# Sharing the table writes of the last two token groups between the sync engine and ScalarE

## What was changed

The eight writes of a group are split. The sync engine sends those of experts 0 to 3, and ScalarE sends those of experts 4 to 7, in the same step of the pipeline, behind its work on the normalized tokens. Both engines wait for the table, and both wait until all eight writes of the group before have landed.

```diff
             g = filed(t, 14)
             if g is not None:
-                routing.write(sp, g)
+                routing.write(sp, g, range(0, E // 2))
...
                 ins.then_inc(x_ready, 1)
+            g = filed(t, 14)
+            if g is not None:
+                routing.write(act, g, range(E // 2, E))
             e = expert(t, 5)
...
-    def write(self, sp, g):
+    def write(self, eng, g, whose):
 
         h = g - FILED
-        sp.wait_ge(self.table_ready, h + 1)
-        wait(sp, self.written, 16 * E * h)
-        for e in range(E):
-            row = sp.value_load(self.base_i[0:1, g % 2, e:e + 1], min_val=0, max_val=(E - 1) * ECAP + G * C)
-            sp.dma_start(self.tab_dram[bass.ds(row, SPAN), :].rearrange("(h l) w -> h (l w)", l=RUN),
+        eng.wait_ge(self.table_ready, h + 1)
+        wait(eng, self.written, 16 * E * h)
+        for e in whose:
+            row = eng.value_load(self.base_i[0:1, g % 2, e:e + 1], min_val=0, max_val=(E - 1) * ECAP + G * C)
+            eng.dma_start(self.tab_dram[bass.ds(row, SPAN), :].rearrange("(h l) w -> h (l w)", l=RUN),
                          self.table[RUNS * e:RUNS * e + RUNS, g % 2, :, :].rearrange("p l w -> p (l w)")).then_inc(self.written, 16)
```

## The program it belongs to

```python
probs = jax.nn.softmax(logits, axis=-1)
gate, idx = jax.lax.top_k(probs, TOP_K)              # TOP_K = 2, 8 experts
mask = jax.nn.one_hot(idx_kf, E, dtype=jnp.int32)
prio = jnp.cumsum(mask, axis=1) * mask - 1           # place of a token in its expert's queue
...
h = jax.nn.relu(jnp.einsum('egcd,edf->egcf', expert_in, wi))
expert_out = jnp.einsum('egcf,efd->egcd', h, wo)
out = jnp.einsum('gsec,egcd->gsd', combine, expert_out)
```

## The kernel as it stood

| | before |
|---|---|
| median of 3 runs | 1552.02 us (1550.24 to 1552.66) |
| the profiled execution: its time / its span | 1552.16 us / 1550.5 us |
| TensorE / VectorE / ScalarE / GpSimd busy | 94% / 71% / 62% / 73% |
| ScalarE idle before its first work of the expert stage | 28.6 us |
| first piece of the chain of waits in the expert stage | at 510.75 us |
| TensorE idle before its first work of the expert stage | 21.8 us, to 520.64 us |
| sync engine's wait for the last table writes to land | 0.7 us |
| table write, issue to landing (min / median / max) | 1.3 / 1.3 / 1.7 us |

### One profiled run, no edit

The page is one execution under the profiler, slowest core; times in us unless marked ns, Lnnn a source line. Parts: engine busy times, 40 slices in busy tenths (PEclk is TensorE's granted clock), DMA queues, the critical chain, the costliest instruction groups (busy, mean ns, idle before and its releaser), DMA issues.

```text
span 1550.5 us, 30886 instructions
## 1 busy us (share of the span) xinstructions
PE 1455.9 (94%) x9278; PEld 1411.6 (91%) x9278; DVE 1102.9 (71%) x3112; ACT 963.1 (62%) x2133; POOL 1137.6 (73%) x907
## 2 busy tenths in 40 slices
PE   5899999899991599999999999999999999999996
PEld 5799898799981599999999999999999999999996
DVE  3589999789887476767666666666666667676764
ACT  1578888678771366666666666656565656565663
POOL 2127777677776388878888888878888888887885
PEclk9899999999995699999999999999999999999998
DMA  1356886344533244454544444445444445444443
GB/s 41 117 142 127 147 146 132 79 92 92 96 77 66 65 94 105 94 105 95 105 96 103 101 97 105 94 99 101 106 91 107 93 106 96 104 95 104 94 104 49
DMA packets 171975, 153.64 MB, mean 99 GB/s; under 512 B 56498, under 2 KB 148529, under 8 KB 171810
## 3 DMA queue, kind: packets, MB, share of 16 engines
q0 software_dynamic: 60160, 63.58, 25.9%
q1 hardware_dynamic: 111650, 88.08, 22.1%
HBM read 56.90 MB, written 58.49 MB: 74 GB/s over the span
## 4 chain that ended last, share of the span: by engine, by line
PE 66%; issue 0%; DMA 0%; POOL 0%; SPq 0%; DVE 0%; ACT 0%; POOLq 0%
PE ps_hid L1421 31%; PE ps_y L1432 21%; PE ps_y L1434 9%; PE ps_xT L1406 4%; POOL out L1320 0%; DMA xrow<-normalized_tokens,tab 0%; DMA tab<-slot_table 0%; SPq L1289 0%; SPq L1286 0%; DVE xmain_lo L1364 0%; SPq L1294 0%; ACT xmain_hi L1329 0%; DVE xrest_lo L1365 0%; SPq L1284 0%; DVE yrow L1393 0%
## 5 line engine op out<-in xcount | busy, mean ns | idle before, releaser
L1320 POOL DMA_INDIRECT out<-yrow,tab x276 | 438.2, 1588 | 124.2 <-issue 106.8
L1432 PE MATMUL ps_y<-wout,hid_hi 128*128 128x384 f32 x1656 | 483.4, 362 | 0.0
L1308 POOL DMA_INDIRECT xrow<-normalized_tokens,tab x276 | 385.1, 1395 | 100.8 <-issue 73.2
L1385 DVE SCALAR_TENSOR_TENSOR hid_lo<-ps_hid,hid_hi 128x384 fp32r<-128x384 f32 x552 | 307.7, 557 | 197.6 <-ACT hid_hi L1350 197.6
L1434 PE MATMUL ps_y<-wout,hid_lo 128*128 128x192 f32 x1656 | 414.6, 250 | 0.0
L1350 ACT ACTIVATE hid_hi<-ps_hid 128x384 fp32r<-128x384 f32 x552 | 271.3, 491 | 221.9 <-PE ps_hid L1421 221.8
L1434 PEld LDWEIGHTS ps_y<-wout,hid_lo 128*128 128x128 f32 x1656 | 316.4, 191 | 0.0
L1432 PEld LDWEIGHTS ps_y<-wout,hid_hi 128*128 128x128 f32 x1656 | 311.0, 188 | 0.0
L1033 POOL DMA_INDIRECT slot_table<-entry,idx x224 | 224.4, 1002 | 68.8 <-issue 65.9
L1358 ACT ACTIVATE yrow<-ps_y,tab 128x192 f32<-128x192 f32 x276 | 116.3, 421 | 160.4 <-PE ps_y L1434 159.0
L1421 PE MATMUL ps_hid<-xmain_hi,wmain_hi 128*128 128x384 f32 x552 | 187.7, 340 | 2.1 <-DVE xrest_lo L1365 2.1
(11 more groups left out here) (285 smaller groups left out, 2703.4 us busy)
## 6 DMA issues: line engine op xcount, KB each, us to landing
wrest<-wi_rest_all SPq DMA_DIRECT2D x92, 384.0 KB, 3.0
out<-h SPq DMA_DIRECT2D x64, 192.0 KB, 4.6
normalized_tokens<-xn SPq DMA_DIRECT2D x64, 192.0 KB
p<-in_x SPq DMA_DIRECT2D x127, 64.0 KB
wo_all<-in_L_ffn_wo SPq DMA_DIRECT2D x8, 576.0 KB
xrow<-normalized_tokens,tab POOLq DMA_INDIRECT x276, 3.3
out<-yrow,tab POOLq DMA_INDIRECT x276, 3.6
normalized_tokens<-xn SPq DMA_DIRECT2D x64, 64.0 KB
```

What stands on the lines that cost most here:

```text
L1308: pool.indirect_dma_start(xrow[:, b % 3, j, :], None, xs_dram, bass.IndirectOffsetOnAxis(ap=tab[:, b % 4, j, 0:1].bitcast(I32), axis=0), b ...
L1320: pool.indirect_dma_start(out, bass.IndirectOffsetOnAxis(ap=tab[:, b % 4, j, 0:1].bitcast(I32), axis=0), yrow[:, b % 2, j, :], None, bound ...
L1385: dve.scalar_tensor_tensor(hid[1][:, f, :], ps_h[:, f % 3, 0:TB], 0.0, hid[0][:, f, :].bitcast(F32), ALU.max, ALU.subtract).then_inc(h_lo, 1)
L1432: pe.matmul(ps_y[:, j, 0:2 * D], slots_f[0], wout[:, b % 2, f, :, :].rearrange("p h d -> p (h d)"), start=(f == 0), stop=False)
```

## Expected

The prediction took the sync engine's queue to bound the time between the stages; the first table read moves from 511.54 to 507.1 us, 4.4 us, with everything behind it, giving 1547.7 us, 8 times in 10 between 1546.2 and 1550.0.

## On the chip

Run time stayed within half a per cent, down by 0.21%.

The changed kernel takes 1548.31 us (median of 22 runs, 1546.63 to 1554.03) where the kernel before takes 1551.95 us (22 runs, 1550.24 to 1555.36). The ratio is 0.9979, with a 95% interval of 0.9973 to 0.9985: 3.3 us less, and between 2.3 and 4.2 us by the interval. The profiled execution took 1546.81 us, with a span of 1545.1 us.

A forecast was written before the change was run, and what follows sets the result against it.

The forecast's parts named there:

- faster by over 0.2%: Whole kernel: the case of a gain above 0.2% (3.1 us), given a chance of 0.77.
- That ScalarE would keep pace: Table writes at the first stage's end: ScalarE issues its four at the sync engine's pace, 1.13 us each.
- The way to the other side: Stage's end: a ScalarE write costs 3.4 us, its four end near 514, about 1556.5 us; slower had chance 0.04.
- That VectorE would come last: Stage's end: VectorE's block lists, ending at 506.16 us, come last, so the first table read starts at about 507.1.
- the meeting of the engines behind VectorE's last instruction: Stage's end: 0.1 us from VectorE's end at 506.16 to the meeting, then 0.79 us to the first table read.
- The first write: Last group's table writes: the first is issued at about 500.9 us instead of 501.08, no longer straight from late token stores.
- That the group before gains nothing: Table writes of the group before the last: sharing them gains nothing, since they had slack.
- That everything behind moves along: After the first table read: landing, gather and TensorE's work move 4.4 us with it; TensorE, gapless 550 to 1530, returns nothing.
- The low clock: TensorE in the first block: its clock, 0.72 of full, follows its start, counted as unchanged within half a microsecond.

## Looking back

### Why the prediction was right

The forecast was 1547.7 us, with a range of 1546.2 to 1550.0, and faster by over 0.2% as the likeliest case; measured were 1548.31 us and a ratio of 0.9979 (0.9973 to 0.9985). The way and the mechanism were right. The gain was somewhat smaller than the forecast 4.3 us (1552.0 to 1547.7): 3.3 by the ratio, 3.6 by the medians. At 0.21% the centre lies just beyond 0.2%, not clear of it.

**The main cause.** At the end of the first stage one queue issued eight table writes in a row, 8.24 us, after the last group's table was ready, and all engines waited for it. With four on each of two queues this takes 3.58 us, and the next stage's first table read comes 7.68 us after the table instead of 11.78: 4.10 us. With only the last group's writes shared the distance is 7.69 us, and that kernel is as fast (ratio 0.9972, 0.9962 to 0.9983). With only the group before it shared it is 10.85 us, and with all eight on ScalarE 10.59 us. So the gain is the two queues at once in the last group. Relieving the sync engine earlier is worth 0.93 us by itself and nothing on top of the sharing, and putting all eight on the idle ScalarE is worth 1.19 us.

The trace agrees with the Trainium skill, "DMA: Bandwidth & Descriptors", section "Issuing engines are not separate DMA queues", which says that starting transfers from several engines at once saves only the time of the sequencer that starts them. It adds that this is usually small beside the transfer. Here it wasn't small, and the measurement decides: a write took 1.08 to 1.13 us to issue with the reading of its row number, and 1.3 us at the median to land, and eight issues in a row stood in the way of one landing.

**That ScalarE would keep pace** (estimated from its reads of 278 ns against 265) held: both queues took 3.58 us for four writes. The way to the other side, three times the cost per write on ScalarE, isn't there. One reading behind this step was wrong without harm: of the 1.13 us per write, the prediction took most for the reading of a row number. In the kernel before, the read itself took 0.27 us at the median, the register work and the check behind it 0.17, and the DMA instruction 0.31; the rest are small steps between them. Nor was ScalarE simply idle in the group before: the changed kernel's ScalarE waited for that group's table and issued its four writes while two of its activations that normalize tokens stood behind them in program order, and these began after 10.35 us without work. That cost nothing here, as the stores of these tokens ended at 494.34 us, ahead of the last table.

**That VectorE would come last**, with the block lists that it works out behind the last table, held, and set the size. With half of the last group's writes left out the distance from table to read stayed at 7.68 us. With a part of VectorE's lists moved ahead of the table it fell to 6.70 us.

**The step that was mis-sized** is the meeting of the engines behind VectorE's last instruction. The prediction put 0.1 us for it and gave no row; at the sync engine, when it was itself the last, this wait was 0.2 us. Measured from VectorE's end are 0.51 us in the changed kernel (504.47 to 504.98) and 0.49 with half of the last group's writes left out. So the read moved by 4.1 us and not by 4.4. The first write, forecast at 1.14 us after the table, came at 0.74, but that had no effect, since the writes weren't last.

**That the group before gains nothing** held in the changed kernel: with its writes shared too the distance is 7.68 us, without 7.69. As long as the last group's eight stay on one queue it doesn't hold, for sharing the group before alone took 0.93 us off.

**That everything behind moves along** held for the 92 blocks: TensorE was busy in all of 980 us in both. The low clock cost a little more than before. The granted clock was 0.50 (1.2 GHz) when the experts began. In the kernel before it had been so from 474 us on: TensorE ran only two short rows of matmuls for the routing (3.2 us busy between 485 and 500 us) and then nothing for 21.8 us (17.5 us after the change). It rose to full (2.4 GHz) within the first block, 4.0 us after the block's first matmul before the change and 5.3 us after it. A matmul of this block starts every 0.32 us at the low clock and every 0.17 us at the high one, so four to five more at the low clock are about 0.6 us. From the block's first matmul to the end of the span it took 1026.21 us before and 1026.84 after, 0.63 more. With 0.25 us gained on the way from the table read to TensorE's first work (9.10 before, 8.85 after), the sum is 4.10 + 0.25 - 0.63 = 3.7 us, as the medians show. The prediction had counted the clock as unchanged within half a microsecond; one trace each puts it just outside. That the sum comes so near to the medians' 3.6 us is in part luck, since the gain itself is known only as 2.3 to 4.2 us.

### What to carry to other kernels

Where a stage ends in a row of small transfers from one queue, count the issues, not the bytes: with a number read for each, one took over a microsecond of the queue, and the row halves when a second idle queue takes half. Before it is split, read which engine comes next to last. That engine sets the gain: here VectorE's lists stopped it at 4.1 us, and with a part of them moved ahead of the table the first read came 5.1 us earlier (11.78 to 6.70), though the moved steps then delayed the table. And time a stage's end from the event that starts its last chain, not from the start of the span: the traces here differ by over a microsecond before the change even acts.

### What the runs showed of the hardware that was not expected

The moment at which TensorE's clock rises doesn't simply follow the start of its work. In three of the four traces with an early first block the rise came later in the block, and the rest of the kernel was longer; in the fourth (a part of VectorE's lists moved ahead of the table) it didn't. Worked out from the matmul rows of each trace:

| kernel | table ready to the block's first matmul | first matmul to the rise of the clock | first matmul to the end of the span |
|---|---|---|---|
| before | 24.5 us | 4.0 us | 1026.2 us |
| all writes on ScalarE | 22.9 us | 2.7 us | 1026.1 us |
| only group 14 shared | 23.6 us | 4.3 us | 1026.4 us |
| part of VectorE's lists ahead of the table | 19.2 us | 3.7 us | 1026.1 us |
| changed | 20.2 us | 5.3 us | 1026.8 us |
| only the last group shared | 20.3 us | 5.6 us | 1027.0 us |
| half the writes left out | 20.4 us | 5.6 us | 1026.8 us |

Against the kernel before, a rise 1.3 to 1.6 us later goes with 0.6 to 0.8 us more to the end. A rise 1.3 us earlier, with all writes on ScalarE, goes with only 0.1 us less: its first block is 0.55 us shorter, but most of that is lost later on. What places the rise stays open, and no experiment was made on it.

The matmuls of the changed kernel around the rise (start us, length us):

```profile
523.20 0.52 PE L1424 MATMUL ps_hid<-xmain_hi,wmain_hi 128*128 128x384 f32 x1
523.52 0.44 PE L1424 MATMUL ps_hid<-xmain_lo,wmain_hi 128*128 128x384 f32 x1
523.80 0.33 PE L1424 MATMUL ps_hid<-xmain_hi,wmain_lo 128*128 128x384 f32 x1
523.97 0.33 PE L1424 MATMUL ps_hid<-xrest_hi,wrest 128*128 128x384 f32 x1
```

The other surprise is the three VectorE additions over eight numbers that took 3.24 us when moved ahead of the table, against 0.53 us where they stood. One of the three took 2.87 us, where each takes 0.15 us in the other kernels, and they began 0.02 us after a GpSimd instruction of 2.87 us. The same pair of lengths stands in the kernel before, at another VectorE instruction:

```profile
482.37 3.41 DVE L1166 TENSOR_TENSOR scan<-scan 128x136 bf16<-128x136 bf16 x3
482.56 2.87 POOL L1086 TENSOR_TENSOR filed<-is_low,vals 128x1600 bf16<-128x1600 bf16 x1
```

Of the 48 runs of that VectorE instruction the median is 0.23 us and the longest 2.88, and each of the seven traces has such a one (2.88 us in all) beside GpSimd's. So a VectorE instruction of either kind, met by this GpSimd instruction, lasted as long as it. It goes the other way too: in the kernel before a GpSimd cast of 16 numbers per partition took 0.29 us at 481.87 us, and 2.27 at 491.71 us, beside a VectorE instruction of 2.29 us. What it is in the one engine's instruction that holds the other's isn't shown; no run varied it.
